# A decoder layer on one core: the weight chain of cross attention in the other order, and no products of ones in rounds 0 to 3

## What was changed

Step A was W_qr times W_kr^T (192 x 64, contraction over 64) and step B took w_kc_q times that (contraction over 192). Now step A is W_qr^T times w_kc_q^T (64 x 128 per head, contraction over 192, the two heads of a pair in the two halves of the partitions), and step B contracts its 64 rows with W_kr^T. `A_sb` has 128 columns where it had 256. The host lays out `wa` accordingly, with the same number of bytes. The wait for `wb` moves from `chain_bu` to `chain_am`. The products of ones in rounds 0 to 3 go; those before the first load stay.

```diff
-WA_N = 2 * (192 + DC)
+WA_N = 4 * DC + 2 * DC + 2 * DC
...
-        A_sb = sb("A_sb", [P, 2, P], scope=early)
+        A_sb = sb("A_sb", [P, P], scope=early)
...
             def step_A(p):
 
                 c = p // 2
-                w = wa_sb[:, c, (p % 2) * 256:(p % 2) * 256 + 256]
-                for q0, q1, o0, o1 in [(0, P, 0, P), (P, 192, 0, DC)]:
-                    for k in range(2):
-                        rows = slice(DC * k, DC * k + DC)
-                        po = DC * k if q0 else 0
-                        mm = pe.matmul(ps[po:po + q1 - q0, 5 + k, q0 // 2:q0 // 2 + DC], w[rows, q0:q1], w[rows, 192:256],
-                                       start=True, stop=True)
+                for k in range(2):
+                    h = 2 * (p % 2) + k
+                    pe.matmul(ps[DC * k:DC * k + DC, 5, 0:P], wa_sb[:, c, h * DC:(h + 1) * DC],
+                              wb_sb[:, c, h * P:(h + 1) * P], start=True, stop=False, tile_position=(0, DC * k))
+                for k in range(2):
+                    rows = slice(DC * k, DC * k + DC)
+                    mm = pe.matmul(ps[rows, 5, 0:P], wa_sb[rows, c, (4 + p % 2) * DC:(5 + p % 2) * DC],
+                                   wb_sb[rows, c, (4 + p % 2) * P:(5 + p % 2) * P], start=False, stop=True,
+                                   tile_position=(DC * k, DC * k))
                 return mm
...
                     if p % 2 == 0:
                         pe.wait_ge(ld_wa[p // 2], 16)
+                        pe.wait_ge(ld_wb[p // 2], 16)
                     mm = step_A(p)
...
                 if p % 2 == 0:
-                    pe.wait_ge(ld_wb[c], 16)
                     pe.wait_ge(ld_wu[c], 16)
                 for k in range(2):
-                    h = 2 * (p % 2) + k
-                    pe.matmul(ps[:, 5 + k, P:P + DC], wb_sb[:, c, h * P:(h + 1) * P], A_sb[:, k, 0:DC], start=True, stop=False)
-                for k in range(2):
                     rows = slice(DC * k, DC * k + DC)
-                    pe.matmul(ps[:, 5 + k, P:P + DC], wb_sb[rows, c, (4 + p % 2) * P:(5 + p % 2) * P],
-                              A_sb[rows, k, DC:P], start=False, stop=True)
+                    pe.matmul(ps[:, 5 + k, P:P + DC], A_sb[rows, :], wa_sb[rows, c, (6 + p % 2) * DC:(7 + p % 2) * DC],
+                              start=True, stop=True, tile_position=(DC * k, 0))
...
-                if r in (0, 1, 2):
-                    keep_warm(2, 4)
                 if r % 2 == 1 and chain_round(r) is not None:
                     chain_bu(chain_round(r) // 2)
-                if r == 3:
-                    keep_warm(2, 4)
...
-                    a.activation(A_sb[:], ps[:, 5:7, 0:P], ACT.Copy).then_inc(A_out, 1)
+                    a.activation(A_sb[:], ps[:, 5, 0:P], ACT.Copy).then_inc(A_out, 1)
```

More of the change, by code:

```diff
@@ L1397, in packed_inputs @@
     woT = z['L0_xattn_Wo'].T.reshape(NH, P, D)
-    wa = np.zeros((4, P, 2, 256), np.float32)
+    wa = np.zeros((4, P, 8, DC), np.float32)
     wb = np.zeros((4, P, 6, P), np.float32)
@@ L1404, in packed_inputs @@
         rows = slice(DC * (h % 2), DC * (h % 2) + DC)
-        wa[g, rows, p, 0:192] = qr[h].T
-        wa[g, rows, p, 192:256] = kr[h].T
+        wa[g, :, k] = qr[h][0:P]
+        wa[g, rows, 4 + p] = qr[h][P:192]
+        wa[g, rows, 6 + p] = kr[h].T
         wb[g, :, k] = cq[h].T[0:P]
```

## The computation

```python
B, S, L = (2, 128, 128)
DIM_Q, H, K, D_C, D_CQ, R = (256, 16, 128, 64, 192, 64)
...
q_hk = (hidden_q @ Wq.T).reshape(b, s, H, K)
q_big = jnp.einsum('bshk,hkq->bshq', q_hk, w_kc_q)
...
q_r = jnp.einsum('bshq,hqr->bhsr', q_big, W_qr)
k_r = jnp.einsum('bld,hdr->bhlr', kv_rope, W_kr)
scores = jnp.einsum('bhsr,bhlr->bhsl', q_r, k_r)
```

## Baseline

| what | value |
|---|---|
| time, median of 3 runs | 248.16 us |
| the runs | 242.75, 248.2, 248.16 us |
| the profiled execution's own time | 242.84 us |
| its span | 241.1 us |
| mean granted TensorE clock in it | 0.995 |
| TensorE products busy | 222.9 us, 92% |
| VectorE busy | 156.3 us, 65% |
| ScalarE busy | 123.3 us, 51% |
| TensorE's share of the chain that ended last | 78% |
| granted clock in the stretches from 0 to 82 us | 1.00 in each |
| bytes moved up to 24.2 us | about 400 GB/s from 7 us on |

### Profiler output for the unedited kernel

One profiled execution on the slowest core, in us unless ns is written; L12 is line 12 of the kernel. 1 busy time (PEld: TensorE's weight loads), 2 busy tenths in 40 slices (PEclk: granted clock), 3 DMA queues, 4 the chain that ended last, 5 costly groups with the idle time before them and its releaser, 6 DMA issues.

```text
span 241.1 us, 4710 instructions
## 1 busy us (share of the span) xinstructions
PE 222.9 (92%) x1762; PEld 154.7 (64%) x1762; DVE 156.3 (65%) x270; ACT 123.3 (51%) x298; POOL 111.1 (46%) x148
## 2 busy tenths in 40 slices
PE   7999999999989969999999999999999869977990
PEld 2765665665855636776677676777777547856870
DVE  2276465656661786468887777382898994358654
ACT  2513555556256264655666665642663553265580
POOL 4295930111121468546666666355464656116102
PEclk9999999999999999999999999999999999999998
DMA  6999700000000590000000000000000000000011
GB/s 229 420 405 405 287 0 3 0 1 3 3 1 11 108 207 6 3 0 0 3 0 1 3 0 3 1 0 3 0 0 3 1 0 3 0 0 3 0 45 44
DMA packets 4341, 13.28 MB, mean 55 GB/s; under 512 B 480, under 2 KB 992, under 8 KB 4192
## 3 DMA queue, kind: packets, MB, share of 16 engines
q1 hardware_dynamic: 3888, 10.90, 11.8%
q0 software_dynamic: 288, 1.57, 3.5%
q10 hardware_dynamic: 144, 0.52, 0.6%
HBM read 14.04 MB, written 0.52 MB: 60 GB/s over the span
## 4 chain that ended last, share of the span: by engine, by line
PE 78%; DVE 12%; ACT 3%; POOL 3%; issue 2%; POOLq 0%; DVEq 0%
PE ps L717 11%; PE ps L730 11%; PE ps L699 8%; PE ps L473 6%; PE ps L678 5%; PE ps L744 5%; PE ps L542 3%; PE ps L521 3%; PE ps L801 3%; PE ps L433 2%; DVE xs L1264 2%; DVE xmneg L1213 2%; PE ps L488 2%; PE ps L624 2%; PE ps L529 2%
## 5 line engine op out<-in xcount | busy, mean ns | idle before, releaser
L368 POOL TENSOR_TENSOR Pq<-Pq,xrcp 128x512 f32<-128x512 f32 x62 | 63.0, 1045 | 44.0 <-DVE xrcp L1227 43.8
L1003 ACT ACTIVATE Pq<-ps,xmneg 128x512 f32<-128x512 f32 x64 | 43.1, 691 | 4.5 <-DVE xmneg L1213 4.5
L717 PE MATMUL ps<-f_sb,Pq 128*128 128x128 f32 x256 | 35.4, 279 | 4.4 <-DVE probs L1222 2.8
L1213 DVE TENSOR_REDUCE xmneg<-ps 128x2 f32<-128x1024 f32 x32 | 37.5, 1214 | 2.6 <-PE ps L699 2.3
L1012 ACT ACTIVATE probs<-ps 128x512 f32<-128x512 f32 x32 | 19.4, 605 | 37.9 <-PE ps L717 37.9
L717 PEld LDWEIGHTS ps<-f_sb,Pq 128*128 128x128 f32 x256 | 27.8, 141 | 15.6 <-issue 11.1
L730 PE MATMUL ps<-probs,kv_dup 128*64 128x256 f32 x256 | 31.2, 385 | 0.1
L1222 DVE COPY probs<-ps 128x512 f32<-128x512 f32 x32 | 22.0, 686 | 13.5 <-PE ps L717 13.5
L943 ACT ACTIVATE probs<-ps 128x1024 f32<-128x1024 f32 x16 | 16.4, 1024 | 20.3 <-PE ps L488 20.3
L337 POOL TENSOR_TENSOR CN<-CT,rcp 128x256 f32<-128x256 f32 x8 | 5.8, 727 | 42.8 <-DVE rcp L1141 35.3
L1110 DVE TENSOR_REDUCE mpad<-ps 128x4 f32<-128x1024 f32 x16 | 19.3, 1209 | 7.7 <-PE ps L473 7.7
(11 more groups left out here) (133 smaller groups left out, 386.0 us busy)
## 6 DMA issues: line engine op xcount, KB each, us to landing
wu_sb<-in_wu SPq DMA_DIRECT2D x4, 640.0 KB, 11.3
wm_sb<-in_wm SPq DMA_DIRECT2D x4, 512.0 KB, 12.1
wb_sb<-in_wb SPq DMA_DIRECT2D x4, 384.0 KB, 10.2
wa_sb<-in_wa SPq DMA_DIRECT2D x4, 256.0 KB, 9.7
w13T<-in_w POOLq DMA_DIRECT2D x1, 1024.0 KB, 8.3
f_sb<-in_f ACTq DMA_DIRECT2D x1, 512.0 KB, 4.7
kvb_sb<-in_kvb SPq DMA_DIRECT2D x1, 512.0 KB, 7.6
x_nat<-in_x_rows SPq DMA_DIRECT2D x1, 512.0 KB, 15.5
```

Of the source, the lines that this page charges most:

```text
L368: g.tensor_tensor(Pq[:, n % 2, qt, hh, :], Pq[:, n % 2, qt, hh, :], xrcp[:, n % 2, qt, hh:hh + 1].broadcast_to([P, LK]), ALU.mult).then_in ...
L717: mm = pe.transpose(ps[:, 4 + hh, kc * P:(kc + 1) * P], Pq[:, n % 2, qt, hh, kc * P:(kc + 1) * P], ident)
L1003: a.activation(Pq[:, n % 2, qt, hh, :], ps[:, 2 * qt + hh, :], ACT.Exp, bias=xmneg[:, n % 2, qt, hh:hh + 1], accum_out=xsums[:, n % 2, qt, ...
L1213: v.tensor_reduce(xmneg[:, n % 2, qt, :], ps[:, 2 * qt:2 * qt + 2, :], AX.X, ALU.max, negate=True).then_inc(xmax_sb, 1)
```

## A guess before measuring

TensorE at full clock was taken to set the pace in rounds 0 to 13. Gains of 1.4 us up to round 4 and 2.9 us from six pairs, less about half a microsecond, took 242.8 to 239.5 us, range 236.8 to 245.0.

## Measured

Change in run time: +1.9%.

The kernel after took 247.25 us (median of 4 runs, 246.77 to 250.59) against 245.45 us before (4 runs, 242.1 to 248.2). The ratio is 1.019, interval 1.014 to 1.024: slower by about 4.6 us, where the prediction had it faster. The profiled execution took 246.77 us, with a span of 245.0 us and a mean granted clock of 0.951; before it was 242.84 us, 241.1 us and 0.995.

What follows compares the result with a forecast made beforehand.

Steps and rivals of the forecast that it cites:

- The step that failed: Rounds 0 to 13: TensorE sets the pace at full granted clock, so work leaving its queue leaves the span.
- a cost of 2 us: Rounds 0 to 3: the products of ones cost 0.54 us a round, about 2 us, not all coming back.
- The other side: Without ones, clock 1.2 GHz up to round 4, roughly 11 us of products doubled: 249 us; over 2% slower 0.10.
- The chain order: Weight chain's second step, two groups becoming one of about 0.37 us: about 0.49 us goes in each of 8 pairs.
- the first (step A) to stay as it was: Weight chain's first step: its 0.63 us stays, give or take 0.1, though 128 columns move instead of 64.
- The ones against the maxima of VectorE: Round 1: maxima end at 16.94 us, so L507 moves from 17.48 only to about 17.05; rounds 2 and 3 likewise.
- the hand-over to cross attention: Where self attention hands over to cross attention, TensorE does wait: about half a microsecond of gain may be lost.
- where the prediction had 1.4: Up to round 4: ones and first two pairs together gain 1.4 us.
- The sum: Whole kernel: 4.3 us gained, less about half a microsecond, giving 238.5 to 239.5 us from 242.8 us.

## Review

### Why the prediction was wrong

**What was predicted, and the cause that decided.** 239.5 us (236.8 to 245.0) was forecast, with a chance of 0.58 for within 2% and 0.32 for faster by more. Measured were 247.25 us, 1.019 (1.014 to 1.024) of the time before: above the range, and slower where faster was expected. That the ratio still reads "within 2%" is luck, as it is two large effects that nearly cancel, one of them put at nothing. The main cause is the granted clock of TensorE, which fell from 2.4 to 1.2 GHz at 16.4 us and came back at 36.9 us once the products of ones in rounds 0 and 1 of self attention were gone (`keep_warm(2, 4)` in the diff, two bf16 products a round that nothing reads). With only these two pairs of ones put back, the clock stayed full and the kernel took 238.12 us, 0.981 of the time before; the stretch from round 2 to round 6 shrank from 19.82 to 11.88 us. The two halves of the change add up to the whole: leaving out the ones alone cost 8.2 us (1.034 of before), the new chain order alone gained 3.5 us (0.985), together 4.7 us slower, and 4.6 us were measured.

**The step that failed.** It was the first: the granted clock is full, so what leaves TensorE's queue leaves the span. The full clock was read from the profile as a given, while it was a product of the work about to be removed. The ones were priced by the time they took, 0.54 us a pair, and their effect on every later product at nothing. Leaving out the ones alone, with the old chain, took 250.99 us, 1.034 of before: they were worth 8 us, not a cost of 2 us.

**The other side was named but rated too low.** The prediction gave this very fall as the strongest way to slower, with 249 us, and a chance of 0.10 for slower by over 2%. The stretch was off: it said up to round 4, about 11 us of products doubled; the fall came in round 1, and the clock was half for 20.5 us, up to the end of round 5. The price, against the kernel with ones in rounds 0 and 1, was 7.9 us from round 2 to round 6 and 8.2 us from the scores of round 0 to the end. In none of the 16 executions without full ones in rounds 0 and 1 was the mean clock above 0.952, and in none of the 8 that had them together with the new chain was it below 0.993. The Trainium skill, page "TensorE: Matmul & The Clock Gate", section "What's actually happening", has the gate set by how busy the engine has been recently. These traces agree that the work ahead of the fall decides, but busy time alone does not tell the cases apart: 4.66 of 4.81 us busy with ones on a corner of the array stood ahead of a fall to 0.50, and 4.67 of 4.81 us with full ones ahead of 1.00.

**The chain order: right, slightly too large.** The second product of the weight chain (step B) was to lose its group of 0.49 us and keep one of 0.37 us, the first (step A) to stay as it was. At full clock after the change, the new step B group takes 0.37 us (41.89 to 42.26 us). From the transposes ahead of it to the output weights a pair takes 0.68 or 0.74 us where it took 1.08 or 1.13 us in the same rounds, and the even round's chain part 1.17 us (38.20 to 39.37) where it took 1.21. That is 0.43 to 0.44 us a pair. The 0.49 us did go, but the transposes ahead of step B now hold TensorE 0.09 us longer (0.31 or 0.37 us where it was 0.22 or 0.28), and the even round gives 0.04 us. With the ones kept in all four rounds the chain order alone measured 3.5 us (0.985, 0.983 to 0.988), which is about 8 times 0.44 us, where 0.49 us a pair would have made 3.9 us.

**The ones against the maxima of VectorE: right for rounds 0 and 1.** The prediction held that not all time of the ones comes back, as the row maxima end later. With none left, TensorE waits 0.69 and 0.37 us for them in rounds 0 and 1, and the ones there cost only 0.09 us: 5.10 us from the scores of round 0 to the transposes of round 1's maxima with them, 5.01 us without. Of rounds 2 and 3, which were to be limited likewise, only the maxima of round 2 held TensorE up (0.25 us at 20.09 us); its transposes in round 3 had no wait. What could be had is in these two rounds: from round 2 to round 6 the kernel with ones only in rounds 0 and 1 takes 11.88 us, the one with ones in all four 12.37 us, 0.5 us more. Their medians, 238.12 and 239.43 us, are 1.3 us apart; the rest of that does not show in the rounds. The half microsecond that was to be lost in the hand-over to cross attention did not show either: from round 4 to the end the kernel with ones only in rounds 0 and 1 gained 2.7 us on the kernel before, 6 times 0.44, and up to round 4 it gained 1.3 us, where the prediction had 1.4.

**The sum was near the truth for a kernel whose clock stays up.** It gave 238.5 to 239.5 us, and the kernel with ones only in rounds 0 and 1 took 238.12 us. Counted from the scores of round 0 to the end it gained 4.0 us (225.1 against 229.1 us), where 4.3 us, less up to half a microsecond, was worked out.

**What is shown and what is open.** Shown: the ones and not the chain order decide; those of rounds 0 and 1 do, as with ones only in rounds 2 and 3 the clock fell at about 16.1 us too and the kernel took 248.5 to 255.1 us; and filled time is not enough, as ones on 32 rows and 32 columns of the array, with the same columns moved and TensorE as busy, gave 247.33 us and half the clock. Open: whether ones on more than the corner but less than the whole array would do, whether one of the two pairs would, and why the return took 20 us.

### What to carry to other kernels

In this kernel a product that computes nothing was not priced by its own time alone. Before taking one out, ask what the granted clock would do to all that follows, and after taking it out look first at the row of the granted clock. Put such products where TensorE waits for another engine anyway (here rounds 0 and 1, where they cost 0.09 us), and take them out where it doesn't (here rounds 2 and 3, 0.5 us in the traces). Take the two halves of a change apart before you read its time: here one was worth 3.5 us and the other cost 8.2 us. And count from an instruction ahead of the change, as the start of round 0 alone moved between 11.2 and 12.1 us from trace to trace.

### What the runs showed of the hardware

- The clock fell although TensorE was busy almost without a gap: with ones on a corner of the array 4.66 of the 4.81 us ahead of the fall were busy, with full ones 4.67 of the same 4.81 us, and only the latter kept 2.4 GHz. What ran besides were fp32 products, many on few rows (17 of 128 in the scores, 64 in part of the chain).
- Sustained work did not bring it back soon: from 17.9 to 31.1 us TensorE was busy for all of the time at 1.2 GHz, and the clock returned only at 36.9 us. The Trainium skill, page "TensorE: Matmul & The Clock Gate", section "What's actually happening", has activity release the throttle; the trace agrees that the clock returns under work, here after 20.5 us at half the clock, and with ones only in rounds 2 and 3 after about 34 us. Both times this was in or just behind a block of products of probabilities and values (L521, 16 instructions). That these brought it back is not shown: in the kernel with ones only in rounds 2 and 3 the first such block, from 36.34 us on, passed without it, and the clock returned in the second.
- Half the clock cost less than double: round 2 to round 6 took 19.82 instead of 11.88 us, a factor of 1.67. The 11.88 us hold two waits of together 0.47 us for the maxima, which are gone at half the clock. The products alone do not double either: the output weights went from 0.58 to 1.05 us from their start to the next (a factor of 1.8). Why is open.
